# One core of Trainium2, a graph layer and a mixture of experts: the first loads and statistics are put in another order

## The chip, the core and the metric

The kernel runs on one core of one Trainium2 chip. The core has five engines that run at the same time and wait for each other by semaphores: TensorE (PE, matrix products; its weight loads are shown as PEld), VectorE (DVE), ScalarE (ACT), GpSimd (POOL) and SyncE (SP, which here only issues DMAs). Sixteen DMA engines move data between device memory (HBM) and the core's buffers. The metric is the device time of one execution in microseconds (us), lower is better. Three runs of the kernel before took 419.6 to 422.08 us, median 420.38.

## The reference

All arrays are float32 except the adjacency matrix (int32, half of its entries 1). N is 4096 nodes, D is 128 features. The kernel computes a hyperbolic graph attention layer on the normalised x, adds x, and puts a mixture of eight experts (two for each token) on top:

```
def _L0_gnn_ref(x, adj, k, W_gcn, W_att, a_att):
    logx = logmap0(x, c)
    Wx = logx[:, 1:] @ W_gcn
    tmp = concatenate([zeros((N, 1)), Wx], axis=1)
    fun7 = proj(expmap0(tmp, c), c)
    h_in = logmap0(fun7, c)
    h = h_in @ W_att
    e = h @ a_att[:F_] + (h @ a_att[F_:]).T
    att = softmax(where(adj > 0, e, MASK_FILL), axis=1)
    emb = proj(elu(att @ h), c)
    return expmap0(sigmoid(logmap0(emb, c)), c)
...
x = x + _L0_gnn_ref(_layernorm(x), adj, 1, W_gcn, W_att, a_att)
x = x + _L0_ffn_ref(_layernorm(x)[None], Wg, bg, W1, b1, W2, b2)[0]
```

Here logmap0 and expmap0 scale each row by a function of its norm and of its first entry (arccosh, cosh, sinh). So most of the layer ahead of the attention is row statistics and functions of one number a row.

## The kernel before

The 4096 nodes are 32 tiles of 128 rows (NT = 32, CH = 8 tiles make a quarter). x is held twice: `x` with nodes on the partitions, for the statistics, and `xT` with features on the partitions, for products. The kernel folds the small weights into one matrix first. TensorE makes three small products, each of which needs the one before it, copied by VectorE: W_att with a_att (L540, copied into `waq` at L1012), W_gcn with that (L542, copied at L1014 to L1018), and the centring of the layer norm with both (L545, copied into `vc` at L1020). Five small tensors come from memory for this: `waT`, `a2`, `wgT`, `waq` and `vraw`. `wgT` and `waq` are written to 127 partitions, the three others to 128. They share one semaphore, and L540 waits for all five.

Then come the feature products L550 (two instructions for each of the 32 tiles, eight groups of four tiles, each group in its own PSUM bank). For each group VectorE copies a column of logits (`take_logits`, L1025), and for each tile ScalarE squares and sums a row (`square_features`, L778). VectorE takes the row statistics of x (`bn_stats`, L1040), makes variances of them (L1047 to L1063), and then exchanges vectors of 32 numbers a partition with ScalarE: ScalarE gives a rough root by a logarithm and an exponential (L765), VectorE sharpens it by a Newton step (`newton`, L1004 to L1006). Six such exchanges follow each other; between them VectorE turns pieces of the adjacency matrix into 0/1 masks (`make_mask`, L1034). L1087 needs the sums of all 32 tiles' squares. At the end TensorE sums x with the weights found (L563), VectorE and ScalarE make the scaled rows `g`, and the attention products begin: L608 for the first block of 512 nodes, L596 for the seven others.

The adjacency matrix comes in 64 pieces of 1 MB (`raw`) into six buffers. SyncE issues the first six without a wait (L359), and each later one when the mask of the piece six before it is made (L362, L398). Of each block of eight pieces four serve one half of the block and four the other; a mask from the second block on can only be written when TensorE is done with that half of the block before.

All order is written out by hand: each engine's program is a list, and waits stand in it as written. SyncE's list begins with the five small tensors, then x and xT by quarters in turn, then `raw`.

Of the kernel before, what the change touches and what calls it, by code (L numbers as in the profile page):

```python
# [47 lines left out]
CH = NT // 4  # L48
# [42 lines left out]
def gnn_moe_kernel(nc, x_rows, xT_in, adjT, wg_in, wgT_in, wa_in, waT_in, a2_in, gate_in, bg_in, w1_in, b1_in, w2_in, b2_in, out):  # L91
# [4 lines left out]
    with ExitStack() as ctx:  # L96
        def sb(name, shape, dt=F32):
            return ctx.enter_context(nc.sbuf_tensor(name, shape, dt))

        def sem(name):  # L100
            return ctx.enter_context(nc.semaphore(name))
# [77 lines left out]
        vc = sb("vc", [P, 256])  # L179
# [34 lines left out]
        ps = [ctx.enter_context(nc.psum_tensor(f"ps{i}", [P, 512], F32)) for i in range(8)]  # L214

        s_small = sem("small_weights_in")
        s_x = [sem(f"x_in{c}") for c in range(4)]
# [5 lines left out]
        s_cdve = sem("centre_matrix")  # L224
# [3 lines left out]
        s_pw = sem("weight_products")  # L228
        s_pwc = sem("weight_products_copied")
# [115 lines left out]
        def _(sp):  # L345
# [1 line left out]
                b, h, k = n // NP, n % NP // GB, n % GB  # L347
                return adjT[GB * b + k, :, PW * h:PW * (h + 1)]

            sp.dma_start(waT[:], waT_in).then_inc(s_small, 16)  # L350
            sp.dma_start(a2[:], a2_in).then_inc(s_small, 16)
            sp.dma_start(wgT[0:DC, :], wgT_in).then_inc(s_small, 16)
            sp.dma_start(waq[0:DC, 0:D], wa_in).then_inc(s_small, 16)
            sp.dma_start(vraw[:, 0:DC], wg_in).then_inc(s_small, 16)
            for c in range(4):
                sp.dma_start(x[:, CH * c:CH * c + CH, :], x_rows[:, CH * c:CH * c + CH, :]).then_inc(s_x[c], 16)
                sp.dma_start(xT[:, 1024 * c:1024 * (c + 1)], xT_in[:, 1024 * c:1024 * (c + 1)]).then_inc(s_xT[c], 16)
            for n in range(RAWS):
                sp.dma_start(raw[:, n, :], piece(n)).then_inc(s_adj[n], 16)  # L359
# [392 lines left out]

        @block.scalar
        def _(act):
            act.preload_act_table_set("natural_log_exp_and_others")
            st = Steps(act, s_as)
            def root(o, v):

                return ((o, v, ACT.Ln, dict(scale=LN_SCALE)), (o, o, ACT.Exp, dict(scale=0.5, bias=nhalf[:])))

            def functions(st, ready, n, done, *ops):

                act.wait_ge(ready, n)
                for i, (o, a, f, kw) in enumerate(ops):
                    ins = act.activation(o, a, f, **kw)  # L765
                    if i < len(ops) - 1:
                        st.step(ins)
                    else:
                        ins.then_inc(done, 1)

            def square_features(first, last):

                for t in range(first, last):

                    act.wait_ge(s_fcd, t // 4 + 1)
                    if t >= 4:
                        act.wait_ge(s_fca, t - 3)
                    act.activation(sqj[:, t % 4, 0:DC], ps[t // 4][:, t % 4 * P:t % 4 * P + DC], ACT.Square,  # L778
                                   accum_out=vec[:, 19, t:t + 1]).then_inc(s_fca, 1)

            square_features(0, 16)
            functions(st, s_va, 1, s_av, *root(vec[:, 3:5, :], vec[:, 0:2, :]))
            square_features(16, 24)
            functions(st, s_va, 2, s_av, *root(vec[:, 7, :], vec[:, 6, :]))
            square_features(24, NT)
            functions(st, s_va, 3, s_av, (vec[:, 8, :], vec[:, 8, :], ACT.Ln, {}))
            functions(st, s_va, 4, s_av, *root(vec[:, 5, :], vec[:, 2, :]))
            functions(st, s_va, 5, s_av, (vec[:, 20, :], vec[:, 9, :], ACT.Exp, {}))
            functions(st, s_va, 6, s_av, (vec[:, 14, :], vec[:, 14, :], ACT.Ln, {}))
# [208 lines left out]
        def _(v):  # L998
            st = Steps(v, s_vs)
# [8 lines left out]

            v.wait_ge(s_const, 1)
            TS(center[:], ident[:], -1.0 / D, None, ALU.add).then_inc(s_cdve, 1)  # L1010
            v.wait_ge(s_pw, 1)
            v.tensor_copy(waq[0:DC, D:G], ps[0][0:DC, 0:1]).then_inc(s_pwc, 1)  # L1012
            v.wait_ge(s_pw, 2)
            v.tensor_copy(vraw[:, DC:P], ps[0][:, D:G]).then_inc(s_cdve, 1)  # L1014
            v.tensor_copy(vraw[:, P:P + D], ps[0][:, 0:D]).then_inc(s_pwc, 1)
            st.did(v.tensor_copy(wpost[:, D:G], ident[:, 0:1]))
            v.wait_ge(s_pwc, 2)
            st.did(v.tensor_copy(wpost[:, 0:D], vraw[:, P:P + D]))  # L1018
            v.wait_ge(s_pw, 3)
            v.tensor_copy(vc[:], ps[0][:, 0:256]).then_inc(s_pwc, 1)  # L1020

            def take_logits(i):

                v.wait_ge(s_ft, i + 1)
                v.tensor_copy(vec[:, 27, 4 * i:4 * i + 4],  # L1025
                              ps[i][:].rearrange("p (a c) -> p a c", a=4)[:, :, DC]).then_inc(s_fcd, 1)

            def make_mask(b, q, first=False):

                n = NP * b + q  # L1030
                v.wait_ge(s_adj[n % RAWS], 16 * (n // RAWS + 1))
                if not first:
                    v.wait_ge(s_at, 2 * b + (q // GB - 1))
                TS(mask[:, q, :], raw[:, n % RAWS, :], 0, None, ALU.is_gt).then_inc(s_mask, 1)  # L1034

            EV, OD = D // 2, DC - D // 2
            for c in range(4):
                v.wait_ge(s_x[c], 16)
                for t in range(CH * c, CH * c + CH):
                    st.did(v.bn_stats(bn[:, t, :], x[:, t, 1:D]))  # L1040
                    if t % CH == CH - 1 and c > 0:
                        take_logits(2 * c - 2)
                        take_logits(2 * c - 1)
            st.settle()
            mean_e, m2_e, mean_o, m2_o = (bn[:, :, i] for i in (1, 2, 4, 5))

# [14 lines left out]
            TS(vec[:, 1, :], vec[:, 18, :], NORM2_MIN, None, ALU.max).then_inc(s_va, 1)  # L1061
            st.settle()
            st.step(TT(vec[:, 11, :], vec[:, 17, :], x[:, :, 0], ALU.subtract))  # L1063
            take_logits(6)
            take_logits(7)
            v.wait_ge(s_va, 1)
            v.wait_ge(s_av, 1)
            newton(st, vec[:, 3:5, :], vec[:, 0:2, :], vt[:, 0:2, :])
# [4 lines left out]
            st.step(TS(vec[:, 6, :], vec[:, 24, :], 1.0, None, ALU.add))  # L1073
            STT(out=vec[:, 6, :], in0=vec[:, 24, :], scalar=-1.0, in1=vec[:, 6, :],
                op0=ALU.add, op1=ALU.mult).then_inc(s_va, 1)
            make_mask(0, 0, True)
            v.wait_ge(s_va, 2)
            v.wait_ge(s_av, 2)
            newton(st, vec[:, 7, :], vec[:, 6, :], vt[:, 0, :])
            TT(vec[:, 8, :], vec[:, 24, :], vec[:, 7, :], ALU.add).then_inc(s_va, 1)  # L1080
            st.did(v.reciprocal(vec[:, 26, :], vec[:, 4, :]))
            make_mask(0, 1, True)
            st.settle()
            v.wait_ge(s_av, 3)
# [591 lines left out]
```

## Time and profile before

| what | value |
|---|---|
| median of three runs | 420.38 us |
| profiled execution, device time | 420.84 us |
| its span in the trace | 419.1 us |
| TensorE busy | 335.3 us, 80% of the span |
| ScalarE, VectorE, GpSimd busy | 277.2, 263.7, 167.5 us |
| moved by DMA | 97.76 MB, mean 233 GB/s |
| first instruction of TensorE, L540 | 11.42 us |
| first attention product, L608 | 49.92 us |

The profile shows one execution. Its time line gives, for each instruction or group of equal ones, the start, the time it took, the engine, the line of the kernel, the tiles written and read, and in square brackets how long the engine had been idle and what ended the wait. The chain of waits is followed back from the last instruction: at each step to what released it, or to the instruction before it on the same engine. The share of the DMA is that of the busy time of all 16 engines. The granted clock (PEclk) is the share of TensorE's full clock that it was given: 1.00 is 2.4 GHz and 0.50 is 1.2 GHz.

### The profile page before, as it was taken

What the parts mean: (1) busy time and instruction counts of PE and PEld (TensorE: products, weight loads), DVE (VectorE), ACT (ScalarE), POOL (GpSimd) and SP (SyncE); (2) the same over time, 40 slices, a digit from 0 to 9 for tenths busy, and PEclk for the clock granted to TensorE, in tenths of its full rate; (3) what the DMA queues carried; (4) which work ended last, traced back from release to release, by engine and by line L of the source; (5) the groups of instructions that cost most, each with busy time, mean ns of one, the idle gap of its engine ahead of it and who ended that gap; (6) DMA issues with size and microseconds to landing.
All of it is one profiled execution on the core that took longest, in us unless ns stands there. A gap on an engine that the chain in (4) does not pass through costs nothing.

```text
span 419.1 us, 9299 instructions
## 1 busy us (share of the span) xinstructions
PE 335.3 (80%) x2196; PEld 293.6 (70%) x2197; DVE 263.7 (63%) x1099; ACT 277.2 (66%) x885; POOL 167.5 (40%) x241
## 2 busy tenths in 40 slices
PE   0732999999999999999962149989899999999600
PEld 0621777877778878787842049988899999999500
DVE  0589854558686888879568888565444444444145
ACT  1261943697989697878575526868788888988500
POOL 4000000000000181817277736888666665677600
PEclk9985899999896989698985558999999999999955
DMA  3999979999999999993921131233222222221189
GB/s 84 366 425 423 409 267 415 425 418 421 424 421 418 393 412 420 389 399 113 413 91 51 45 75 55 78 91 97 81 81 66 76 63 76 64 78 58 47 289 312
DMA packets 35212, 97.76 MB, mean 233 GB/s; under 512 B 5890, under 2 KB 20352, under 8 KB 26848
## 3 DMA queue, kind: packets, MB, share of 16 engines
q1 hardware_dynamic: 30720, 87.87, 54.9%
q0 software_dynamic: 4448, 9.39, 6.3%
q8 instruction: 17, 0.28, 0.3%
q14 instruction: 27, 0.22, 0.1%
HBM read 85.23 MB, written 12.01 MB: 232 GB/s over the span
## 4 chain that ended last, share of the span: by engine, by line
PE 70%; DVE 12%; DMA 8%; SPq 3%; issue 3%; ACT 2%; DVEq 0%; POOL 0%; POOLq 0%
PE ps L596 24%; PE ps L708 15%; PE ps L698 15%; PE ps L608 4%; DMA raw<-in_adjT 3%; PE ps L619 3%; PE ps L618 3%; DMA x<-in_x_rows 3%; PE ps L563 2%; PE ps L642 2%; PE ps L687 2%; DMA yplane<-planes 1%; DVE mask L1034 1%; PE ps L634 1%; DVE x L1639 1%
## 5 line engine op out<-in xcount | busy, mean ns | idle before, releaser
L596 PE MATMUL ps<-mask,g 128*128 128x512 f32 x448 | 116.2, 420 | 0.5 <-ACT mask L896 0.5
L596 PEld LDWEIGHTS ps<-mask,g 128*128 128x128 f32 x448 | 90.1, 204 | 20.8 <-ACT mask L896 0.8
L493 POOL TENSOR_TENSOR still<-nhalf 128x1 f32<-128x1 f32 x79 | 18.9, 239 | 197.2 <-DVE slot L1374 168.8
L932 ACT ACTIVATE hT<-ps,w1c 128x128 f32<-128x128 f32 x284 | 81.0, 368 | 12.9 <-PE ps L698 11.4
L698 PE MATMUL ps<-xsT,w1c 128*128 128x128 f32 x568 | 76.7, 279 | 4.7 <-issue 4.7
L508 POOL DMA_INDIRECT disp<-xrow,slot x64 | 71.7, 1120 | 18.3 <-issue 18.0
L708 PE MATMUL ps<-w,hT 128*128 x568 | 75.3, 276 | 0.2 <-issue 0.2
L515 POOL DMA_INDIRECT planes<-ys,yid x71 | 70.4, 992 | 12.3 <-issue 11.9
L1034 DVE TENSOR_SCALAR mask<-raw 128x2048 fp32r<-128x2048 int32 x57 | 69.1, 1221 | 9.6 <-PE ps L596 5.8
L698 PEld LDWEIGHTS ps<-xsT,w1c 128*128 128x128 f32 x568 | 70.2, 194 | 5.7 <-issue 5.6
L708 PEld LDWEIGHTS ps<-w,hT 128*128 128x128 f32 x568 | 68.9, 192 | 0.6 <-issue 0.4
L1534 DVE TENSOR_SCALAR w1c<-w1b 128x516 f32 x71 | 31.0, 437 | 38.8 <-issue 32.3
L1543 DVE TENSOR_TENSOR ya<-ps,b2c 128x128 f32<-128x128 f32 x71 | 20.6, 290 | 31.5 <-PE ps L708 25.2
L942 ACT ACTIVATE ys<-ya,xs 128x128 f32<-128x128 f32 x71 | 28.7, 405 | 13.5 <-DVE ya L1543 12.6
L948 ACT ACTIVATE xsT<-ps 128x128 f32<-128x128 f32 x71 | 20.7, 295 | 3.3 <-PE ps L687 3.3
L765 ACT ACTIVATE bv<-bv 128x4 f32<-128x4 f32 (+1 forms) x40 | 7.9, 198 | 20.0 <-DVE bv L1264 10.3
L687 PE MATMUL ps<-ident,xs 128*128 128x128 f32 x71 | 19.6, 283 | 1.6 <-DMA xs<-disp 1.3
L778 ACT ACTIVATE sqj<-ps 128x127 bf16<-128x127 f32 x32 | 8.3, 291 | 16.4 <-DVE vec L1025 16.3
L634 PE MATMUL ps<-ident,xrow 128*128 128x128 f32 x32 | 6.4, 334 | 15.9 <-DVE xrow L1431 15.9
L1537 DVE TENSOR_SCALAR b2c<-b2b 128x128 f32 x71 | 17.7, 249 | 0.0
L894 ACT ACTIVATE mask<-raw 128x2048 fp32r<-128x2048 int32 x7 | 13.4, 1911 | 4.6 <-PE ps L608 4.3
L634 PEld LDWEIGHTS ps<-ident,xrow 128*128 128x128 f32 x32 | 4.6, 169 | 16.9 <-DVE xrow L1431 16.3
(235 smaller groups left out, 492.6 us busy)
## 6 DMA issues: line engine op xcount, KB each, us to landing
raw<-in_adjT SPq DMA_DIRECT2D x64, 1024.0 KB, 10.3
xs<-disp SPq DMA_DIRECT2D x71, 65.0 KB
yplane<-planes SPq DMA_DIRECT2D x16, 256.0 KB, 5.5
x<-in_x_rows SPq DMA_DIRECT2D x4, 512.0 KB, 9.0
xT<-in_xT SPq DMA_DIRECT2D x4, 512.0 KB, 9.4
w1b<-in_w SPq DMA_DIRECT2D x1, 2048.0 KB, 9.5
w<-in_w SPq DMA_DIRECT2D x1, 2048.0 KB, 13.4
out<-x SPq DMA_DIRECT2D x8, 256.0 KB, 5.7
```

The lines of the kernel that those rows point to most:

```text
L508: pool.indirect_dma_start(disp, bass.IndirectOffsetOnAxis(slot[:, b % XR, i:i + 1], axis=0), xrow[:, b % XR, k, c, :], None).then_inc(s_sc ...
L515: pool.indirect_dma_start(planes, bass.IndirectOffsetOnAxis(yid[:, j:j + 1], axis=0), ys[:, j, :], None).then_inc(s_yo[j], 16)
L596: m = mmul(ps[par][:], g[:, k, HALF * h + a, :], edges[:, a], start=(h == 0 and a == 0 and k == 0), stop=(h == 1 and a == HALF - 1 and k = ...
L687: pe.transpose(turned_bank(j), xs[:, j, 0:D], ident[:]).then_inc(s_T, 1)
L698: m = mmul(ps[j % 2][:, k * P:(k + 1) * P], w1c[:, j % 4, k * P:(k + 1) * P], xsT[:, j % 4, :], start=True, stop=True)
L708: m = mmul(result_bank(j), hT[:, j % 4, k * P:(k + 1) * P], w2[:, bass.ds(e * H + k * P, P)], start=(k == 0), stop=(k == HK - 1))
L932: m = act.activation(hT[:, j % 4, k * P:(k + 1) * P], ps[j % 2][:, k * P:(k + 1) * P], ACT.Gelu, bias=w1c[:, j % 4, H + k:H + k + 1])
L942: act.activation(ys[:, j, :], ya[:, j % 2, :], ACT.Copy, scale=xs[:, j, D:D + 1]).then_inc(s_ys, 1)
L948: act.activation(xsT[:, j % 4, :], turned_bank(j), ACT.Copy).then_inc(s_Tc, 1)
L1034: TS(mask[:, q, :], raw[:, n % RAWS, :], 0, None, ALU.is_gt).then_inc(s_mask, 1)
L1534: TS(w1c[:, j % 4, :], w1bf[:, bass.ds(e * HB, HB)], 1.0, None, ALU.mult)
L1543: TT(ya[:, j % 2, :], result_bank(j), b2c[:, j, :], ALU.add).then_inc(s_ya, 1)
```

## The change

The change moves work and adds none. SyncE issues x in four quarters first, then xT in four quarters, then `raw` as before. The five small tensors are issued by ScalarE, at the head of its list. On VectorE the statistics of 24 tiles stand ahead of the first copy of the weights' steps, those of four tiles behind this copy, and those of the last four behind the copies of the second product. The columns of logits are taken later, two and two behind the variances and the first two roots' steps, and the last four together. On ScalarE the first root stands ahead of all squares; the squares of eight, eight and sixteen tiles follow behind the first root, the second and the logarithm.

```
             def piece(n):
...
-            sp.dma_start(waT[:], waT_in).then_inc(s_small, 16)
-            sp.dma_start(a2[:], a2_in).then_inc(s_small, 16)
-            sp.dma_start(wgT[0:DC, :], wgT_in).then_inc(s_small, 16)
-            sp.dma_start(waq[0:DC, 0:D], wa_in).then_inc(s_small, 16)
-            sp.dma_start(vraw[:, 0:DC], wg_in).then_inc(s_small, 16)
             for c in range(4):
                 sp.dma_start(x[:, CH * c:CH * c + CH, :], x_rows[:, CH * c:CH * c + CH, :]).then_inc(s_x[c], 16)
+            for c in range(4):
                 sp.dma_start(xT[:, 1024 * c:1024 * (c + 1)], xT_in[:, 1024 * c:1024 * (c + 1)]).then_inc(s_xT[c], 16)
...
         def _(act):
+            act.dma_start(waT[:], waT_in).then_inc(s_small, 16)
+            act.dma_start(a2[:], a2_in).then_inc(s_small, 16)
+            act.dma_start(wgT[0:DC, :], wgT_in).then_inc(s_small, 16)
+            act.dma_start(waq[0:DC, 0:D], wa_in).then_inc(s_small, 16)
+            act.dma_start(vraw[:, 0:DC], wg_in).then_inc(s_small, 16)
             act.preload_act_table_set("natural_log_exp_and_others")
...
-            square_features(0, 16)
             functions(st, s_va, 1, s_av, *root(vec[:, 3:5, :], vec[:, 0:2, :]))
-            square_features(16, 24)
+            square_features(0, 8)
             functions(st, s_va, 2, s_av, *root(vec[:, 7, :], vec[:, 6, :]))
-            square_features(24, NT)
+            square_features(8, 16)
             functions(st, s_va, 3, s_av, (vec[:, 8, :], vec[:, 8, :], ACT.Ln, {}))
+            square_features(16, NT)
...
+            def statistics(t0, t1):
+                v.wait_ge(s_x[t0 // CH], 16)
+                for t in range(t0, t1):
+                    st.did(v.bn_stats(bn[:, t, :], x[:, t, 1:D]))
+
+            for c in range(3):
+                statistics(CH * c, CH * c + CH)
             v.wait_ge(s_pw, 1)
             v.tensor_copy(waq[0:DC, D:G], ps[0][0:DC, 0:1]).then_inc(s_pwc, 1)
+            statistics(3 * CH, 3 * CH + CH // 2)
             v.wait_ge(s_pw, 2)
...
```

VectorE's list from the constant `center` to the variances, before. `waq`, `vraw`, `wpost` and `vc` are the copies of the weights' products, `bn` holds the statistics, and a copy into `vec` from `ps` is a column of logits:

```order
L1010 TENSOR_SCALAR center<-ident 128x128
L1012 COPY waq<-ps 127x1
L1014 COPY vraw<-ps 128x1
L1015 COPY vraw<-ps 128x128
L1016 COPY wpost<-ident 128x1
L1018 COPY wpost<-vraw 128x128
L1020 COPY vc<-ps 128x256
L1040 BN_STATS bn<-x 128x6 x16
L1025 COPY vec<-ps 128x4 x2
L1040 BN_STATS bn<-x 128x6 x8
L1025 COPY vec<-ps 128x4 x2
L1040 BN_STATS bn<-x 128x6 x8
```

The same place after the change:

```order
L1011 TENSOR_SCALAR center<-ident 128x128
L1031 BN_STATS bn<-x 128x6 x24
L1036 COPY waq<-ps 127x1
L1031 BN_STATS bn<-x 128x6 x4
L1039 COPY vraw<-ps 128x1
L1040 COPY vraw<-ps 128x128
L1041 COPY wpost<-ident 128x1
L1043 COPY wpost<-vraw 128x128
L1031 BN_STATS bn<-x 128x6 x4
L1046 COPY vc<-ps 128x256
L1051 TENSOR_TENSOR vec<-bn 128x32
```

All statistics now stand ahead of `vc`, and no column of logits is between them.

ScalarE's list from its start to the second exponential of one number a row, before. `sqj` is written by the squares, the others are roots and functions of `vec`:

```order
L755 ACT_TABLE_LOAD
L778 ACTIVATE sqj,vec<-ps 128x127 x16
L765 ACTIVATE vec<-vec 128x64
L765 ACTIVATE vec<-vec,nhalf 128x64
L778 ACTIVATE sqj,vec<-ps 128x127 x8
L765 ACTIVATE vec<-vec 128x32
L765 ACTIVATE vec<-vec,nhalf 128x32
L778 ACTIVATE sqj,vec<-ps 128x127 x8
L765 ACTIVATE vec<-vec 128x32 x2
```

And after the change, with the five issues at its head:

```order
L751 DMA waT<-in_w_attT 128x127
L752 DMA a<-in_a 128x1
L753 DMA wgT<-in_w_gcnT 127x128
L754 DMA waq<-in_w_att 127x128
L755 DMA vraw<-in_w_gcn 128x127
L756 ACT_TABLE_LOAD
L766 ACTIVATE vec<-vec 128x64
L766 ACTIVATE vec<-vec,nhalf 128x64
L779 ACTIVATE sqj,vec<-ps 128x127 x8
L766 ACTIVATE vec<-vec 128x32
L766 ACTIVATE vec<-vec,nhalf 128x32
L779 ACTIVATE sqj,vec<-ps 128x127 x8
```

The first root no longer has sixteen squares ahead of it; sixteen squares now come behind the logarithm.

SyncE's list after the change begins with the eight DMAs of x and xT and the first twelve of `raw`:

```order
L344 UNCONDITIONAL_BRANCH
L351 DMA x<-in_x_rows 128x1024 x4
L353 DMA xT<-in_xT 128x1024 x4
L355 DMA raw<-in_adjT 128x2048 x6
L358 DMA raw<-in_adjT 128x2048 x6
```

The five small tensors that stood ahead of x are gone from it.

## Rows read from the trace of the kernel before

**Rows 1.** The page, chain that ended last: share of the span by engine.

```profile
PE 70%; DVE 12%; DMA 8%; SPq 3%; issue 3%; ACT 2%; DVEq 0%; POOL 0%; POOLq 0%
```

**Rows 2.** Time line of SyncE's queue: start, us taken, line, what is issued.

```profile
1.71 0.33 SPq L352 DMA_DIRECT2D wgT<-in_w_gcnT  x1
2.08 1.76 SPq L353 DMA_DIRECT2D waq<-in_w_att  x1
3.89 2.92 SPq L354 DMA_DIRECT2D vraw<-in_w_gcn  x1
6.85 0.43 SPq L356 DMA_DIRECT2D x<-in_x_rows  x1
```

**Rows 3.** Windows: busy time of engines, granted clock, share of the DMA, GB/s.

```profile
core 0: us, PE busy (x) PEld busy (x) DVE busy (x) ACT busy (x) POOL busy (x), PEclk, DMA share, GB/s
...
3.50:5.00 1.50, 0.00 (x0) 0.00 (x0) 0.00 (x0) 0.00 (x0) 1.16 (x7) 1.00 0.07 20
5.00:7.00 2.00, 0.00 (x0) 0.00 (x0) 0.00 (x0) 0.00 (x0) 1.46 (x3) 1.00 0.07 22
...
11.00:13.00 2.00, 1.33 (x4) 1.00 (x4) 0.16 (x1) 0.00 (x0) 0.00 (x0) 1.00 0.97 299
...
28.00:38.00 10.00, 0.00 (x0) 0.00 (x0) 9.41 (x31) 3.83 (x25) 0.00 (x0) 0.52 1.01 420
```

**Rows 4.** DMA view of 3.6 to 6.6 us: packets and bytes moved.

```profile
DMA packets 128, 0.07 MB, mean 22 GB/s; under 512 B 1, under 2 KB 128, under 8 KB 128
```

**Rows 5.** DMA issues by line: count, KB each, median us to landing.

```profile
raw<-in_adjT SPq DMA_DIRECT2D x64, 1024.0 KB, 10.3
...
x<-in_x_rows SPq DMA_DIRECT2D x4, 512.0 KB, 9.0
xT<-in_xT SPq DMA_DIRECT2D x4, 512.0 KB, 9.4
...
disp<-spare POOLq DMA_DIRECT2D x1, 455.0 KB, 6.9
```

**Rows 6.** GpSimd's dispatch (L508): landing in 144 to 164 us, then 210 to 224.

```profile
DMA to landing us min/median/max: 5.7/6.0/7.4
...
DMA to landing us min/median/max: 2.3/2.3/3.4
```

**Rows 7.** Time line of TensorE, 10 to 58 us.

```profile
11.42 0.59 PE L540 MATMUL ps<-a,waT 128*127 128x1 f32 x2 [11.42 <-DMA vraw<-in_w_gcn]
...
15.24 7.04 PE L550 MATMUL ps<-vc,xT 128*128 128x128 f32 x48 [0.52 <-DVE vc L1020]
...
49.92 7.59 PE L608 MATMUL ps<-mask,g 128*128 128x512 f32 x32
```

**Rows 8.** Time line of VectorE, 14 to 58 us.

```profile
14.76 0.42 DVE L1020 COPY vc<-ps 128x256 f32<-128x256 f32 x1 [1.05 <-PE ps L545]
...
18.71 0.16 DVE L1025 COPY vec<-ps 128x4 f32<-128x4 f32 x1 [0.39 <-PE ps L550]
18.95 1.64 DVE L1040 BATCH_NORM_STATS2 bn<-x 128x6 f32<-128x127 f32 x8
...
23.18 0.20 DVE L1047 TENSOR_TENSOR vec<-bn 128x32 f32<-128x32 f32 x1
...
26.14 0.55 DVE L1004 RECIPROCAL vt<-vec 128x64 f32<-128x64 f32 x1
...
28.40 1.22 DVE L1034 TENSOR_SCALAR mask<-raw 128x2048 fp32r<-128x2048 int32 x1
...
32.03 0.18 DVE L1087 TENSOR_SCALAR vec<-vec 128x32 f32<-128x32 f32 x1
...
57.62 3.50 DVE L1034 TENSOR_SCALAR mask<-raw 128x2048 fp32r<-128x2048 int32 x3 [2.96 <-PE ps L608]
```

**Rows 9.** Time line of ScalarE: squares of tiles 0 and 7.

```profile
18.36 0.28 ACT L778 ACTIVATE sqj<-ps 128x127 bf16<-128x127 f32 x1 [16.29 <-DVE vec L1025]
...
20.12 0.32 ACT L778 ACTIVATE sqj<-ps 128x127 bf16<-128x127 f32 x1
```

More of the change, by code:

```diff
@@ L1010, in _ @@
             TS(center[:], ident[:], -1.0 / D, None, ALU.add).then_inc(s_cdve, 1)
[L1011 to L1020, printed above, removed]
             def take_logits(i):
@@ L1036, in _ @@
             EV, OD = D // 2, DC - D // 2
-            for c in range(4):
-                v.wait_ge(s_x[c], 16)
-                for t in range(CH * c, CH * c + CH):
+            def statistics(t0, t1):
+                v.wait_ge(s_x[t0 // CH], 16)
+                for t in range(t0, t1):
                     st.did(v.bn_stats(bn[:, t, :], x[:, t, 1:D]))
-                    if t % CH == CH - 1 and c > 0:
-                        take_logits(2 * c - 2)
-                        take_logits(2 * c - 1)
+            for c in range(3):
+                statistics(CH * c, CH * c + CH)
+            v.wait_ge(s_pw, 1)
+            v.tensor_copy(waq[0:DC, D:G], ps[0][0:DC, 0:1]).then_inc(s_pwc, 1)
+            statistics(3 * CH, 3 * CH + CH // 2)
+            v.wait_ge(s_pw, 2)
+            v.tensor_copy(vraw[:, DC:P], ps[0][:, D:G]).then_inc(s_cdve, 1)
+            v.tensor_copy(vraw[:, P:P + D], ps[0][:, 0:D]).then_inc(s_pwc, 1)
+            st.did(v.tensor_copy(wpost[:, D:G], ident[:, 0:1]))
+            v.wait_ge(s_pwc, 2)
+            st.did(v.tensor_copy(wpost[:, 0:D], vraw[:, P:P + D]))
+            statistics(3 * CH + CH // 2, NT)
+            v.wait_ge(s_pw, 3)
+            v.tensor_copy(vc[:], ps[0][:, 0:256]).then_inc(s_pwc, 1)
             st.settle()
@@ L1063, in _ @@
             st.step(TT(vec[:, 11, :], vec[:, 17, :], x[:, :, 0], ALU.subtract))
-            take_logits(6)
-            take_logits(7)
+            take_logits(0)
+            take_logits(1)
             v.wait_ge(s_va, 1)
@@ L1075, in _ @@
                 op0=ALU.add, op1=ALU.mult).then_inc(s_va, 1)
+            take_logits(2)
+            take_logits(3)
             make_mask(0, 0, True)
@@ L1081, in _ @@
             st.did(v.reciprocal(vec[:, 26, :], vec[:, 4, :]))
+            for i in range(4, 8):
+                take_logits(i)
             make_mask(0, 1, True)
```

## The prediction

> **What bounds the kernel now.** I read the chain of waits first. By its shares the kernel is bound by TensorE over most of the span [rows 1]; the change works only on the first 50 us, in which TensorE is mostly waiting. So the question is one number: when the first attention product (L608) can start, now 49.92 us [rows 7]. Behind that point everything shifts with it. The next masks wait for TensorE's first half (the three masks at 57.62 sat idle 2.96 us for L608 [rows 8]), and the `raw` loads behind them (L398) reuse the buffers that these masks read, so from here on TensorE paces the loads too, whenever they began. A start of attention that comes d us earlier or later moves the end by d.
>
> The profiled execution took 420.84 us (span 419.1); the three runs shown have the median 420.38. I sum against 420.84 and take half a microsecond off for the median.
>
> Back from 49.92 the timeline gives a chain in four pieces. (1) L540, TensorE's first instruction, waits to 11.42 us for the five small weights [rows 7]. (2) Three small products with VectorE copies between them lead to `vc` (copied at 14.76, L1020) and to the feature products L550 at 15.24 [rows 7, 8]. (3) VectorE's statistics of x, then roots on ScalarE and Newton steps, to L1087 at 32.03 [rows 8]. (4) From there to L608: 49.92 - 32.03 = 17.9 us, which the change leaves alone.
>
> **Why the small weights land at 11.42.** SyncE's queue shows two odd issues, 1.76 us for `waq` and 2.92 us for `vraw`, beside 0.33 to 0.43 for its neighbours [rows 2]. The DMA windows say why: from 3.5 to 7 us the 16 engines are 0.07 busy and move 20 to 22 GB/s [rows 3], against 420 GB/s and 1.01 when all work. One engine of sixteen (0.06) is at work. `wgT` and `waq` are written to 127 partitions; such a DMA is not spread. In the 3.0 us window there are 128 packets with 0.07 MB [rows 4]: one packet a row of 512 bytes, 3.0 / 128 = 23 ns each. Two tensors are 254 packets and 6.0 us on this one engine, and x, issued behind them, waits too.
>
> **The change part by part.**
>
> *Issue.* SyncE gives up five issues, so x goes out near 0.8 us and not at 6.85 [rows 2]: 6 us earlier for x, xT and the first six pieces of `raw`. None of this is on the chain by itself: x waits for nobody that matters now, and VectorE's own wait for x in this stretch is under 1 us. It frees the chain only if the weights land as early as now.
>
> *The weights on ScalarE's queue.* Their own issue time costs nothing: ScalarE's first work that matters is a root some 6 us behind the weights. What counts is what the one engine now has beside the 254 small packets. Until now these went first and alone. The last weight then lands when the engine has done everything: start at about 2.0 us; 14 DMAs, 10.49 MB at the 420 GB/s of 28 to 38 us [rows 3], 25.0 us; 254 small packets, 6.0 us; the spare rows that GpSimd writes, 455 KB [rows 5] at the same rate, 1.1 us; the 8 packets each of the three other weights, about 0.6 us; 0.8 us to land (an estimate; the last weights' packets should end near 3.5 + 6.0 = 9.5 and L540 starts at 11.42, with the spare rows between). Sum 35.5 us: **24.1 us later than 11.42**.
>
> That no trace row shows two queues of hardware DMAs at once makes this the unknown of the sum. Its nearest row is GpSimd's dispatch, one large packet an engine and a semaphore write: it lands in 6.0 us beside SyncE's `raw` loads and in 2.3 us without them [rows 6]. So a second queue is not served after the first one's backlog (`raw` takes 10.3 us to land), nor untouched by it: two packets cost 3.7 us, 1.8 each, part of it a fixed depth. The lower end is that a stream waits once and then flows: 11.4 to 15 us for the landing. The upper end is a turn for every packet with the loads at the 299 GB/s of 11 to 13 us [rows 3] while x and xT come: 4.19 MB then take 14.0 and not 10.0 us, landing 39.5. I take the turn for every packet, because both queues' packets are single rows (128 packets for 127 rows) and a dispatch's two packets are held up more than one packet of `raw` (8192 bytes, 0.31 us) could do.
>
> *Statistics ahead of the weights' steps.* 24 tiles of `bn_stats` move in front of L1012's wait, 8 into the gaps while TensorE makes the next product. Those 8 (1.64 us for eight, 0.82 for four) go four by four into VectorE's waits for L542 and L545, the latter 1.05 us of idle time ahead of L1020 [rows 8], so `vc` is ready as long after L540 as now: 15.24 - 11.42 = 3.8 us. When the weights are late this cover is more than enough.
>
> *The chain after the weights, counted from L540.* Now: L550 +3.8, the steps behind the statistics (from L1047) at 23.18 are +11.8, the Newton step L1004 at 26.14 is +14.7, L1087 at 32.03 is +20.6, L608 +38.5 [rows 7, 8]. Changed: these steps follow `vc` at +3.8 and take 2.35 to +6.1; the second column of logits needs TensorE's eighth tile and comes, as now, at 18.71 - 11.42 = +7.3 [rows 8]; L1004 follows at +7.6, 7.1 us sooner than now. Then 2.3 us to the mask, with two more copies of logits (0.25) in front: mask at +10.1 (now +17.0). Here ScalarE takes over: 32 squares at (20.12 - 18.36) / 7 = 0.25 us each [rows 9] now stand behind the roots. Eight run from +7.5 to +9.5, the second root to +10.6, eight to +12.6, a logarithm to +12.9, the last sixteen to +17.0. VectorE is at +14.2 and waits some 2.8 us for them: L1087's step comes at +17.1, not +20.6. **3.5 us are gained**, half of what the statistics gave. L563 and the masks from there on are as now; in 28 to 38 us the granted clock was 0.52 [rows 3], nearly all of it the lower of the two levels, 1.2 GHz, with TensorE idle; it will idle some 10 us again there, so I leave the products of that stretch as they are.
>
> *Sum.* 420.84 + 24.1 - 3.5 = 441.4; less 0.5 for the median: **441 us**, slower by 4.9%. Two numbers decide: the landing of the last weight, and 3.5.
>
> **The rivals.**
>
> *A: the turn for every packet*, as above, 441; with its bounds of 33.5 (no spare rows, no landing time) to 39.5 us for the landing, 439 to 445.
>
> *B: turns of many packets.* If the engine takes a batch of small packets before it turns, 254 are through in four or five turns, and between them stand as many DMAs of x with 512 KB / 420 GB/s = 1.25 us each: the weights land 5 to 6 us later than now, 16.5 to 17.5. Less the 3.5, the time is 421.9 to 423.4 on the same basis, 422 for the median. For it: the dispatch's packets wait only 3.7 us. Against it: as above. The Trainium skill gives such a rule (DMA: Bandwidth & Descriptors, section Queues, rings and completion order): an engine goes round its queues by whole packets, each of some 9 to 17 descriptors, at most 64. Were a row one descriptor of such a packet, the time would be B's; in the window of 128 packets for 127 rows a packet is one row [rows 4], which makes the same rule lead to A. The same page (section Issuing engines are not separate DMA queues) says that queues of several issuers share the 16 engines and only issue time is saved, usually little; rows 2 put that saving at 6 us for x, but for the weights at none.
>
> *C: the weights aren't held up (not slower).* If ScalarE's queue comes first on that engine, or its stream is let through after one wait at its start, which x's first packets can't lengthen, the weights land at 11.4 as now. Then only the 3.5 us count: 417.3, 417 for the median. It decides below a landing of 14.9 us, the point where delay and gain cancel. For it: the weights are issued at the same 0.8 us as x, with an empty engine. Against it: x's first four DMAs are issued within 2 us and fill it.
>
> *That the change doesn't do what it says* comes to C with nothing gained: were the squares to delay L1087 by another 3.5 us, 420.4. I count it in C and B.
>
> **How the numbers follow.** A 0.71, B 0.14, C 0.12, other 0.03. A measurement of this kernel tells about 0.5% from no change, some 2 us. C is faster, B lies around the border of same and slower, A is slower: faster 0.13, same 0.09, slower 0.78. A alone holds 439 to 445. To leave out no more than 2 in 10 the range must take in B: 420 to 446, and it leaves out C.
>
> **What would show it.** In the changed profile TensorE's first product waits for a DMA of the weights: A near 35 us, B near 17, C near 11. The DMA windows from 2 to 30 us are full in A, and x and xT land before 20 us with VectorE idle behind its 24 `bn_stats`. VectorE's wait for ScalarE's squares shows as 2 to 3 us ahead of L1095. L608 starts near 70 us in A, 35 us behind the first product whichever case holds. The forecast is wrong if the weights land early, or if the distance from the first product to L608 isn't near 35.

## The result, and the profile after

The changed kernel takes **443.45 us** (median; 442.85 to 444.05) where the kernel before, on the same chip, takes 420.88. The ratio is 1.054, 95% interval 1.051 to 1.058: 22.6 us are lost. The forecast was 441.0. The profiled execution has a span of 441.5 us, against 419.1 before, 22.4 more.

The time line of TensorE's first 80 us answers to [rows 7] (L536, L546 and L604 are L540, L550 and L608 of before):

```profile
37.98 0.58 PE L536 MATMUL ps<-a,waT 128*127 128x1 f32 x2 [37.98 <-DMA vraw<-in_w_gcn]
38.82 0.80 PE L538 MATMUL ps<-waq,wgT 127*128 127x129 f32 x2 [0.25 <-DVE waq L1036]
...
41.80 9.95 PE L546 MATMUL ps<-vc,xT 128*128 128x128 f32 x64 [0.52 <-DVE vc L1046]
...
72.54 7.57 PE L604 MATMUL ps<-mask,g 128*128 128x512 f32 x32
```

The first product waits for a DMA of the weights until 37.98, not 11.42: 26.56 us later. From there to the first attention product it is 72.54 - 37.98 = 34.56 us, not 38.50: 3.94 less. The attention begins 22.62 us later.

The issues at the head of ScalarE's list (start, us taken):

```profile
0.79 0.41 ACTq L751 DMA_DIRECT2D waT<-in_w_attT  x1
...
1.71 0.55 ACTq L753 DMA_DIRECT2D wgT<-in_w_gcnT  x1
2.29 7.59 ACTq L754 DMA_DIRECT2D waq<-in_w_att  x1
9.91 23.09 ACTq L755 DMA_DIRECT2D vraw<-in_w_gcn  x1
33.03 1.28 ACT L756 ACT_TABLE_LOAD   x1 [33.03 <-issue]
```

And those of SyncE, which answer to [rows 2]:

```profile
0.79 2.02 SPq L351 DMA_DIRECT2D x<-in_x_rows  x4
2.85 2.25 SPq L353 DMA_DIRECT2D xT<-in_xT  x4
5.13 5.88 SPq L355 DMA_DIRECT2D raw<-in_adjT  x6
```

SyncE has all its fourteen DMAs out by 11 us. ScalarE sits on its own issues: `vraw`'s takes 23.09 us (2.92 before), and the engine comes to its table load at 33.03.

What the DMA engines did is shown by the DMA view of three windows, 8 to 32, 20 to 30 and 34 to 38 us. Its columns are the queue, packets, MB and the share of 16 engines; q1 is SyncE's queue, q10 ScalarE's, q0 GpSimd's:

```profile
q1 hardware_dynamic: 1521, 8.65, 95.2%
q0 software_dynamic: 128, 0.47, 5.7%
q10 hardware_dynamic: 92, 0.05, 0.6%
...
q1 hardware_dynamic: 574, 4.18, 100.7%
q10 hardware_dynamic: 33, 0.02, 0.6%
...
DMA packets 143, 0.08 MB, mean 21 GB/s; under 512 B 25, under 2 KB 141, under 8 KB 141
...
q10 hardware_dynamic: 140, 0.07, 5.7%
```

From 8 to 32 us an engine got, in the mean, 1521 / 16 = 95 packets of SyncE's queue, and ScalarE's queue 92 in all. From 20 to 30 it is 36 to 33: one small packet in 10 / 33 = 0.30 us. At 34 us SyncE's queue has 3 packets left and ScalarE's 140. Some two dozen of these are `vraw`'s, whose rows are 508 bytes (25 packets of the window are under 512 B). The windows of the same trace:

```profile
core 0: us, PE busy (x) PEld busy (x) DVE busy (x) ACT busy (x) POOL busy (x), PEclk, DMA share, GB/s
2.00:4.00 2.00, 0.00 (x0) 0.00 (x0) 0.29 (x1) 0.00 (x0) 1.59 (x9) 1.00 0.82 217
4.00:6.00 2.00, 0.00 (x0) 0.00 (x0) 0.84 (x5) 0.00 (x0) 1.35 (x8) 1.00 0.90 326
6.00:8.00 2.00, 0.00 (x0) 0.00 (x0) 1.57 (x9) 0.00 (x0) 0.84 (x1) 1.00 0.93 359
...
8.00:16.00 8.00, 0.00 (x0) 0.00 (x0) 2.46 (x13) 0.00 (x0) 0.00 (x0) 1.00 1.02 307
...
12.00:14.00 2.00, 0.00 (x0) 0.00 (x0) 0.00 (x0) 0.00 (x0) 0.00 (x0) 1.00 1.06 313
14.00:16.00 2.00, 0.00 (x0) 0.00 (x0) 0.00 (x0) 0.00 (x0) 0.00 (x0) 1.00 1.04 250
...
28.00:32.00 4.00, 0.00 (x0) 0.00 (x0) 0.00 (x0) 0.00 (x0) 0.00 (x0) 1.00 0.98 407
...
34.00:38.00 4.00, 0.02 (x1) 0.02 (x1) 0.00 (x0) 0.31 (x1) 0.00 (x0) 1.00 0.07 21
```

From 34 to 38 us the share is 0.07, one engine of sixteen, at 21 GB/s, as in [rows 3].

VectorE's time line answers to [rows 8] (L1031 is `bn_stats`, L1036 the first copy, L1015 a column of logits, L1095 the step that needs all squares):

```profile
7.22 3.24 DVE L1031 BATCH_NORM_STATS2 bn<-x 128x6 f32<-128x127 f32 x16 [0.43 <-DMA x<-in_x_rows]
38.61 0.16 DVE L1036 COPY waq<-ps 127x1 f32<-127x1 f32 x1 [28.15 <-PE ps L536]
...
41.32 0.42 DVE L1046 COPY vc<-ps 128x256 f32<-128x256 f32 x1 [0.27 <-PE ps L541]
41.66 0.20 DVE L1051 TENSOR_TENSOR vec<-bn 128x32 f32<-128x32 f32 x1
...
45.62 0.16 DVE L1015 COPY vec<-ps 128x4 f32<-128x4 f32 x1 [1.41 <-PE ps L546]
...
55.10 0.18 DVE L1095 TENSOR_SCALAR vec<-vec 128x32 f32<-128x32 f32 x1 [1.92 <-ACT sqj L779]
```

VectorE has the statistics of 24 tiles by 10.5 us and then waits 28.15 us for the product of the weights.

Last, the chain that ended last, by engine (as [rows 1]) and the head of its shares by line:

```profile
PE 44%; ACT 19%; DVE 19%; DMA 9%; issue 4%; ACTq 2%; SPq 1%; DVEq 0%; POOL 0%; POOLq 0%
PE ps L694 14%; PE ps L704 14%; DMA vraw<-in_w_gcn 6%; PE ps L604 3%; PE ps L592 3%; DVE mask L1024 3%; ACT xrow L870 2%; PE ps L559 2%; ACT te L855 2%; ACT L852 2%; ACT sqj L847 2%; ACT vec L858 2%; ACT L860 2%; ACTq L754 2%; PE ps L683 2%
```

The wait for the weights is now on it, as two lines: `vraw`'s DMA with 6% and the issue L754 with 2%.

### The profile page after: what moved, and what is told of

Same layout as the page of the kernel before. It is cut to its first block, busy times and chain, and to the rows that moved or that the text cites. A ratio compares the mean times of both kernels' runs of the same rounds, so it can differ in the third digit from the quotient of the medians.

```text
span 441.5 us, 9299 instructions
## 1 busy us (share of the span) xinstructions
PE 330.0 (75%) x2196; PEld 290.0 (66%) x2197; DVE 262.9 (60%) x1099; ACT 276.8 (63%) x885; POOL 166.0 (38%) x241
## 4 chain that ended last, share of the span: by engine, by line
PE 44%; ACT 19%; DVE 19%; DMA 9%; issue 4%; ACTq 2%; SPq 1%; DVEq 0%; POOL 0%; POOLq 0%
PE ps L694 14%; PE ps L704 14%; DMA vraw<-in_w_gcn 6%; PE ps L604 3%; PE ps L592 3%; DVE mask L1024 3%; ACT xrow L870 2%; PE ps L559 2%; ACT te L855 2%; ACT L852 2%; ACT sqj L847 2%; ACT vec L858 2%; ACT L860 2%; ACTq L754 2%; PE ps L683 2%
## 5 line engine op out<-in xcount | busy, mean ns | idle before, releaser
L592 PE MATMUL ps<-mask,g 128*128 128x512 f32 x448 | 108.0, 398 | 5.5 <-ACT mask L897 5.5
L592 PEld LDWEIGHTS ps<-mask,g 128*128 128x128 f32 x448 | 83.9, 190 | 24.2 <-ACT mask L897 6.7
L694 PE MATMUL ps<-xsT,w1c 128*128 128x128 f32 x568 | 78.2, 282 | 4.7 <-issue 4.7
L504 POOL DMA_INDIRECT disp<-xrow,slot x64 | 70.7, 1104 | 18.3 <-issue 18.0
L694 PEld LDWEIGHTS ps<-xsT,w1c 128*128 128x128 f32 x568 | 71.5, 198 | 5.7 <-issue 5.6
L704 PEld LDWEIGHTS ps<-w,hT 128*128 128x128 f32 x568 | 69.8, 194 | 0.3 <-issue 0.2
L536 PE MATMUL ps<-a,waT 128*127 128x1 f32 x2 | 0.6, 362 | 38.0 <-DMA vraw<-in_w_gcn 38.0
L536 PEld LDWEIGHTS ps<-a,waT 128*127 128x127 f32 x2 | 0.5, 312 | 37.7 <-DMA vraw<-in_w_gcn 37.7
L766 ACT ACTIVATE bv<-bv 128x4 f32<-128x4 f32 (+1 forms) x40 | 7.9, 199 | 24.4 <-DVE bv L1317 10.5
## 6 DMA issues: line engine op xcount, KB each, us to landing
xT<-in_xT SPq DMA_DIRECT2D x4, 512.0 KB, 13.1
```

The lines of the kernel that those rows point to most:

```text
L504: pool.indirect_dma_start(disp, bass.IndirectOffsetOnAxis(slot[:, b % XR, i:i + 1], axis=0), xrow[:, b % XR, k, c, :], None).then_inc(s_sc ...
L592: m = mmul(ps[par][:], g[:, k, HALF * h + a, :], edges[:, a], start=(h == 0 and a == 0 and k == 0), stop=(h == 1 and a == HALF - 1 and k = ...
L694: m = mmul(ps[j % 2][:, k * P:(k + 1) * P], w1c[:, j % 4, k * P:(k + 1) * P], xsT[:, j % 4, :], start=True, stop=True)
L704: m = mmul(result_bank(j), hT[:, j % 4, k * P:(k + 1) * P], w2[:, bass.ds(e * H + k * P, P)], start=(k == 0), stop=(k == HK - 1))
```

## The experiments

The theory is case A: the engine that holds the 254 small packets takes one packet from each queue in turn, and the last weight lands when that engine has done SyncE's fourteen DMAs too. Rivals for the 22.6 us: the new orders on VectorE and ScalarE, a delay that goes with the small packets' own number or bytes, or the blocked issue of `vraw`. "Landing" below is the start of the first product, "distance" the time from there to the first attention product. Both come from one execution of each kernel: before and e6, whose queues are the same, land at 11.42 and 12.03, so half a microsecond of landing tells nothing.

**The orders without the queues (e1), and the queues without the orders (e2).** The edit of e1 on the changed kernel, whose removal on ScalarE mirrors it:

```
+            sp.dma_start(waT[:], waT_in).then_inc(s_small, 16)
...
+            sp.dma_start(vraw[:, 0:DC], wg_in).then_inc(s_small, 16)
             for c in range(4):
                 sp.dma_start(x[:, CH * c:CH * c + CH, :], x_rows[:, CH * c:CH * c + CH, :]).then_inc(s_x[c], 16)
```

> The changed kernel, but the five small tensors stand at the head of SyncE's queue again, ahead of x. If the turn-taking on one DMA engine is the whole loss, the first product L540 of before (L536 here) starts near 11.4 us again. The 24 bn_stats that stand ahead of the first copy must then wait for x, which is issued behind the weights: the third quarter lands near 16, the copy comes near 18 and not 12, and the 3.9 us that the new order gained are lost to it: 422 to 424 us. If the new order of VectorE and ScalarE is worth its 3.9 us wherever the weights stand: 417. If the new order itself costs: above 426.

Measured: 423.72 us, ratio 1.013 (1.005 to 1.021). e2 is the kernel before with the diff's first two pieces alone (SyncE's and ScalarE's issues):

> The kernel before, with the issues alone changed: x in four quarters, then xT, from SyncE, the five small tensors from ScalarE. Theory of the turns: the weights land near 38 us as in the changed kernel, L608 comes some 37.7 us later (38.5 less the waits for x and xT that are gone): 445 to 448 us, 2 to 4 us more than the changed kernel. If the loss came from the order of VectorE and ScalarE: near 421.

Measured: 445.94 us, ratio 1.063 (1.058 to 1.068); landing 37.61, distance 37.39. So the queues alone cost more than the whole change, and the orders don't cause the loss. But e1 shows that they bring nothing either where x comes behind the weights, as its time line says, of TensorE first and VectorE below:

```profile
12.52 0.58 PE L541 MATMUL ps<-a,waT 128*127 128x1 f32 x2 [12.52 <-DMA vraw<-in_w_gcn]
18.70 0.80 PE L543 MATMUL ps<-waq,wgT 127*128 127x129 f32 x2 [5.60 <-DVE waq L1036]
...
13.89 4.70 DVE L1031 BATCH_NORM_STATS2 bn<-x 128x6 f32<-128x127 f32 x24 [10.79 <-DMA x<-in_x_rows]
18.51 0.14 DVE L1036 COPY waq<-ps 127x1 f32<-127x1 f32 x1
```

The product is done at 13.1 us, but its copy stands behind 24 `bn_stats` of an x that has just come, and TensorE idles 5.60 us for it.

**ScalarE's new order alone (e6).** The last piece of the diff on ScalarE, on the kernel before:

```
-            square_features(0, 16)
             functions(st, s_va, 1, s_av, *root(vec[:, 3:5, :], vec[:, 0:2, :]))
-            square_features(16, 24)
+            square_features(0, 8)
...
-            square_features(24, NT)
+            square_features(8, 16)
             functions(st, s_va, 3, s_av, (vec[:, 8, :], vec[:, 8, :], ACT.Ln, {}))
+            square_features(16, NT)
```

> The kernel before with one thing changed: ScalarE's first root stands ahead of all squares and the squares follow as eight, eight and sixteen. Queues, loads and VectorE's list are as before. My theory: alone this brings nothing and costs, since VectorE still comes to the roots late while the last sixteen squares (4 us) now stand behind the logarithm: about 422 to 424. Rival: the squares fit into ScalarE's waits, and the time stays at 420.5 within a microsecond. In both L540 stays at 11.4 us.

Measured: 424.45 us, ratio 1.007 (1.003 to 1.011), 0.45 us above the range given; distance 42.12, that is 3.62 more than before, and VectorE's wait for the squares accounts for it:

```profile
36.86 0.18 DVE L1087 TENSOR_SCALAR vec<-vec 128x32 f32<-128x32 f32 x1 [3.51 <-ACT sqj L778]
```

The roots ahead of the squares are a loss alone, as VectorE comes to the roots no sooner.

**Fewer large packets beside the weights (e5).** SyncE waits for the weights before it issues `raw`:

```
+            sp.wait_ge(s_small, 16 * 5)
             for n in range(RAWS):
                 sp.dma_start(raw[:, n, :], piece(n)).then_inc(s_adj[n], 16)
```

> The changed kernel, but SyncE waits for the five small tensors ahead of the first raw piece, so that only the eight DMAs of x and xT, 64 packets an engine, are in its queue beside them. Theory of the turns: the small packets that are left when xT is in run alone at 23 ns each; the weights land at 22 to 25 us and not at 38, L604 follows 34.6 us later at 57 to 59: 427 to 431 us. If ScalarE's queue has a fixed lag, or the two 127-row DMAs are slow by themselves beside any traffic: the first product stays near 38 and the time near 443.

Measured: 427.66 us, ratio 1.018 (1.015 to 1.020); landing 22.51, distance 35.03. Of the 26.56 us 15.5 go with six DMAs that have nothing to do with the weights. What is left is the same pattern behind x and xT, as its window of 18 to 20 us shows:

```profile
18.00:20.00 2.00, 0.00 (x0) 0.00 (x0) 0.00 (x0) 0.69 (x1) 0.00 (x0) 1.00 0.10 24
```

**Half of the small packets (e10).** wgT is written as 112 and 15 partitions, waq as before (the wait of the first product counts the added DMA, here and below):

```
-            act.dma_start(wgT[0:DC, :], wgT_in).then_inc(s_small, 16)
+            act.dma_start(wgT[0:112, :], wgT_in[0:112, :]).then_inc(s_small, 16)
+            act.dma_start(wgT[112:DC, :], wgT_in[112:DC, :]).then_inc(s_small, 16)
```

> The changed kernel, but wgT alone is written as 112 and 15 partitions and so spread over the engines; waq stays one DMA of 127 rows on one engine. This halves the small packets of that engine from 254 to about 135. Theory of a turn for every packet: some 120 small packets still go one by one between the large ones of SyncE's queue, which lasts to about 33 us, so the first product only gains the part that ran alone behind it: it starts at 33 to 35 us, and the time is 439 to 441. Rival, that the delay goes with the number or the bytes of the small packets: half of the 26.6 us are gone, first product near 25, 430.

Measured: 439.55 us, ratio 1.044 (1.037 to 1.051):

```profile
35.68 0.58 PE L536 MATMUL ps<-a,waT 128*127 128x1 f32 x2 [35.68 <-DMA vraw<-in_w_gcn]
```

Half of the packets gone saves 2.3 us of 26.6; the rival had foretold 13. (The landing is 0.7 above the range given, the time within it.) The delay hangs on what SyncE has queued, as long as enough small packets are left to alternate with: some 135 here, against 112 large ones.

**Both tensors spread (e3), and the same by SyncE ahead of x (e4).** e3 adds the same split of `waq`; e4 has the seven DMAs at the head of SyncE's list instead:

```
+            act.dma_start(waq[0:112, 0:D], wa_in[0:112, :]).then_inc(s_small, 16)
+            act.dma_start(waq[112:DC, 0:D], wa_in[112:DC, :]).then_inc(s_small, 16)
```

> The changed kernel, with wgT and waq loaded in two DMAs each (112 partitions and 15), still from ScalarE. If the loss is that 254 packets on one engine take turns with SyncE's packets, the same packets over 16 engines are 40 a queue: 40 turns of 0.18 us behind a start at 2 us, the weights land at 10 to 11 us, the 24 bn_stats end near 10.5, L604 near 45.5: 415.5 to 417.5 us. If ScalarE's queue is served late as a whole, beside or behind SyncE's fourteen DMAs, spreading changes little: 435 to 443.

Measured: 419.95 us, ratio 0.999 (0.996 to 1.003), landing 15.62, distance 33.89. The loss is gone, but the landing is 5 us later than I expected, and so the time is too.

> The changed kernel, with wgT and waq in two DMAs each as in the run before, and all seven small DMAs at the head of SyncE's queue. Turns: the weights land by 5 us, x starts near 3.5 us and its third quarter lands near 8, the 24 bn_stats end near 9.6 and set the first copy; L604 near 44: 413.5 to 416 us. If what the seven issues cost SyncE (0.4 us each, 2.9) delays x as much as it gains: no better than the run before, 416 to 418.

Measured: 420.99 us, ratio 1.002 (0.999 to 1.004). A miss. The landing is early, at 5.34, but the copy of the product into `waq` stands behind 24 `bn_stats`, for which the third quarter of x came only at 12.95:

```profile
12.97 1.63 DVE L1033 BATCH_NORM_STATS2 bn<-x 128x6 f32<-128x127 f32 x8 [0.59 <-DMA x<-in_x_rows]
14.53 0.14 DVE L1038 COPY waq<-ps 127x1 f32<-127x1 f32 x1
```

I had put x at the full rate, which did not hold: VectorE waited for its first quarter to 9.21. I had also left out the 455 KB of spare rows that GpSimd writes in those microseconds.

**The spare rows later (e7 on e3, e8 on e4, e12 on the changed kernel).** The edit is one wait:

```
+            pool.wait_ge(s_xT[3], 16)
             pool.dma_start(disp[E * REGION:, :].rearrange("(e p) r -> p e r", p=P), spare).then_inc(s_spare, 16)
```

> The run e3 (wgT and waq spread, from ScalarE) with GpSimd's write of the spare rows held back until xT is in. In e3 the weights' packets were through by 13 us and landed at 15.6, and x's and xT's packets of 8 to 15 us took up to twice their 0.16 us while the spare rows were written. If that write is the cause, the weights land at 10 to 11.5, L604 at 44.5 to 45.5: 415 to 417 us. If the slow stretch is the loads' own start: as e3, 420.

Measured: 416.76 us, ratio 0.992 (0.989 to 0.994), landing 12.33, distance 35.27. The time is within the range given; the landing (10 to 11.5) and the start of attention (47.60, given 44.5 to 45.5) are not.

> The run e4 (wgT and waq spread, at the head of SyncE's queue) with the spare rows held back until xT is in. If their write slowed x in 6 to 16 us, x's third quarter lands near 9 and not at 12.95, the 24 bn_stats end near 10.5, L604 near 44.5: 414.5 to 416.5 us. If not: as e4, 421.

Measured: 417.35 us, ratio 0.992 (0.989 to 0.995), above the range given. The copy into `waq` comes at 13.81, 0.7 us sooner than in e4; the third quarter of x came at 11.66 and not near 9. But VectorE no longer waited for it:

```profile
9.19 4.70 DVE L1034 BATCH_NORM_STATS2 bn<-x 128x6 f32<-128x127 f32 x24 [6.09 <-DMA x<-in_x_rows]
```

The 24 `bn_stats` run without a gap from 9.19, when the first quarter is in, and e4's began at 9.21. So the late first quarter of x sets this copy, with the spare rows moved or not; why it takes 5.2 us to land stays open. Both versions are faster than either kernel, against before by 0.8%: small, but both intervals end below 1.

> The changed kernel, but GpSimd waits for the last quarter of xT before it writes the spare rows. If this write was what held the loads at 250 to 318 GB/s from 9 to 15 us, SyncE's loads end 1 to 2 us sooner and the first product starts at 36 to 37 us, time 441.5 to 442.5. If the slow stretch belongs to x and xT themselves, the first product stays at 38 and the time at 443.5.

Measured: 443.27 us, ratio 1.052 (1.044 to 1.059), landing 37.51. The time is that of the changed kernel, and a landing 0.47 us sooner tells nothing (e2, with the queues of the changed kernel, has 37.61). Its windows:

```profile
8.00:16.00 8.00, 0.00 (x0) 0.00 (x0) 2.31 (x12) 0.00 (x0) 0.00 (x0) 1.00 1.02 401
...
12.00:14.00 2.00, 0.00 (x0) 0.00 (x0) 0.00 (x0) 0.00 (x0) 0.00 (x0) 1.00 1.06 429
14.00:16.00 2.00, 0.00 (x0) 0.00 (x0) 0.00 (x0) 0.00 (x0) 0.00 (x0) 1.00 1.03 431
...
24.00:28.00 4.00, 0.00 (x0) 0.00 (x0) 0.00 (x0) 0.00 (x0) 0.00 (x0) 1.00 1.01 365
28.00:32.00 4.00, 0.00 (x0) 0.00 (x0) 0.00 (x0) 0.00 (x0) 0.00 (x0) 1.00 0.70 295
```

The slow stretch does belong to the write: 12 to 16 us now runs at 430 and not at 313 and 250 GB/s, and 24 to 28 at 365 and not 422. My reading, which no run tests by itself, is that a landing that waits for everything gains little when the write only comes at another time. In e7, where the landing is near 12 us, the same move brings 3.3 us (15.62 to 12.33).

**The late issue of `vraw` (e11).** Its line stands ahead of those of `wgT` and `waq`:

> The changed kernel with vraw issued ahead of wgT and waq on ScalarE's queue, so that its issue no longer waits for room behind their 254 small packets. If the late issue of vraw (it ended at 33 us) made the first product 2.5 us later than I forecast, the product starts at 35 to 36 us. If only the work queued on the one engine counts, it stays at 37 to 38, with vraw landed long before. Time 441 or 443.5.

Measured: 442.86 us (one execution), landing 38.11, now on `waq`, whose issue is the one that is held (17.82 us):

```profile
38.11 0.59 PE L536 MATMUL ps<-a,waT 128*127 128x1 f32 x2 [38.11 <-DMA waq<-in_w_att]
```

So the late issue of `vraw` is not the cause. That a blocked issue is a sign of the full queue is inferred from this.

**One queue, the weights behind x (e9).** SyncE issues the five tensors between x and xT:

```
                 sp.dma_start(x[:, CH * c:CH * c + CH, :], x_rows[:, CH * c:CH * c + CH, :]).then_inc(s_x[c], 16)
+            sp.dma_start(waT[:], waT_in).then_inc(s_small, 16)
...
+            sp.dma_start(vraw[:, 0:DC], wg_in).then_inc(s_small, 16)
             for c in range(4):
```

> The changed kernel, but SyncE issues the five small tensors itself, between x and xT: the same packets, behind x as well, in one queue. Without turns between queues the one engine works off x (32 packets), then 254 small ones in 6.0 us, then xT: the weights land at 14 to 16 us, L604 at 49 to 51: 419 to 422 us. If it is their place behind x that costs, and not the second queue: 435 or more.

Measured: 422.61 us, ratio 1.005 (1.002 to 1.008), landing 16.88, distance 34.31: later than the 14 to 16 us expected, and 0.6 us slower than the range. The same unspread packets, early on, with no second queue to alternate with, cost 5.5 us of landing and not 26.6.

What comes behind the start of attention stays within 367.8 to 370.0 us in all but e4. The profiled executions of e4, e5, e7 and e8 were the longest of their kernels (424.62, 429.01, 419.25 and 420.18 us), so their spans lie above the medians given. In us, from the profiled execution of each:

| kernel | landing | attention starts | distance | span | span - start |
|---|---|---|---|---|---|
| before | 11.42 | 49.92 | 38.50 | 419.1 | 369.2 |
| after | 37.98 | 72.54 | 34.56 | 441.5 | 369.0 |
| e1, orders alone | 12.52 | 52.06 | 39.54 | 421.2 | 369.1 |
| e2, queues alone | 37.61 | 75.00 | 37.39 | 443.4 | 368.4 |
| e3, both spread | 15.62 | 49.51 | 33.89 | 418.0 | 368.5 |
| e4, spread, SyncE first | 5.34 | 50.37 | 45.03 | 422.8 | 372.4 |
| e5, `raw` later | 22.51 | 57.54 | 35.03 | 427.2 | 369.7 |
| e6, ScalarE's order | 12.03 | 54.15 | 42.12 | 422.2 | 368.1 |
| e7, e3 and spare late | 12.33 | 47.60 | 35.27 | 417.4 | 369.8 |
| e8, e4 and spare late | 5.35 | 48.32 | 42.97 | 418.3 | 370.0 |
| e9, one queue | 16.88 | 51.19 | 34.31 | 419.6 | 368.4 |
| e10, one spread | 35.68 | 69.73 | 34.05 | 437.5 | 367.8 |
| e11, `vraw` first | 38.11 | 72.89 | 34.78 | 441.1 | 368.2 |
| e12, spare late | 37.51 | 71.54 | 34.03 | 441.4 | 369.9 |

## Why the prediction came out, and where it missed

**What bounds, and the shift.** "A start of attention that comes d us earlier or later moves the end by d" held in size: 22.62 us later at the start, 22.4 in the span. The reason given for it, that TensorE paces everything from there, is only half of it. The windows of before and of after, 100 to 150 and 150 to 200 us, in this order:

```profile
100.00:150.00 50.00, 49.46 (x221) 39.03 (x219) 38.75 (x143) 42.47 (x103) 4.15 (x4) 0.90 1.01 412
150.00:200.00 50.00, 50.00 (x235) 40.20 (x235) 40.71 (x174) 42.22 (x112) 26.17 (x22) 0.86 0.87 345
```

```profile
100.00:150.00 50.00, 47.96 (x218) 37.94 (x216) 35.17 (x106) 42.18 (x100) 0.00 (x0) 1.00 1.01 421
150.00:200.00 50.00, 47.23 (x242) 37.86 (x243) 40.94 (x175) 42.06 (x111) 19.69 (x17) 0.97 1.01 414
```

Before, TensorE is busy nearly throughout at mean granted clocks of 0.90 and 0.86 (a mixture of 2.4 GHz and stretches at 1.2). After, it has 1.00 and 0.97, almost all 2.4 GHz, but is idle 2 and 2.8 of 50 us, with the DMA engines full at 421 and 414 GB/s. What ended the idle time stands with the group of the attention products of the seven later blocks, before and after:

```profile
L596 PE MATMUL ps<-mask,g 128*128 128x512 f32 x448 | 116.2, 420 | 0.5 <-ACT mask L896 0.5
L592 PE MATMUL ps<-mask,g 128*128 128x512 f32 x448 | 108.0, 398 | 5.5 <-ACT mask L897 5.5
```

The same 448 products are busy 8.2 us less after the change, and the idle time ahead of them, which masks made by ScalarE ended, is 5.0 us more. So TensorE did not pace everything after the change: ScalarE's masks held it too, and the chain that ended last goes through ScalarE with 19% of the span where it was 2%. The loads of `raw` don't show as the reason, full as the DMA engines were: they were as full from 100 to 150 us before, and in the whole changed run the engines that make masks waited for `raw` once, 0.2 us. That shift and span agree to 0.2 us is luck as far as the forecast goes. It took neither effect into account, and no run here took them apart or shows what made ScalarE late.

**The landing.** The mechanism was right, the term was mis-sized: 35.5 us forecast, 37.98 measured, and this is the step that failed. The count of turns was near: 112 large packets were to be matched one for one, and at 34 us, with some two dozen of the 140 packets left being `vraw`'s, about 138 of the 254 small ones had gone. The completion write that ends each DMA (128 packets for 127 rows in [rows 4]) and GpSimd's 128 packets, 8 an engine, were not counted; with them an estimate gives 112 + 14 + 8 = 134. The sum is the same either way, as it takes all 254 at one price. That price was close: 512 bytes at 21 GB/s are 24 ns, 23 in the forecast.

What was too cheap is "10.49 MB at the 420 GB/s". From 2 to 8 us the windows show 217, 326 and 359 GB/s, 301 in the mean, which costs 6 x (1 - 301 / 420) = 1.7 us. And the spare rows cost more than their bytes: from 8 to 16 us total traffic runs at 307 GB/s, and in e12, where the write comes later, at 401: another 8 x (1 - 307 / 401) = 1.9 us above the 1.1 in the sum. Together that is 3.6 us, more than the 2.5 missing, so other terms must have been too dear. This split is an estimate from the windows; no run shows it, and e12's landing did not come clearly sooner. The upper end of 39.5, made with 299 GB/s, held the measured value.

**Packets, one row each.** The reading of [rows 4] is borne out by the 95 turns to 92 packets, which also settles the rivals. B, turns of many packets, would have put the landing at 17 and C at 11.4; neither occurred. The Trainium skill (DMA: Bandwidth & Descriptors, section Queues, rings and completion order) says that an engine goes round its queues by whole packets. By that rule, with one 512-byte row a packet, the alternation follows, and the trace agrees with its 33 small packets in 10 us. The argument from GpSimd's dispatch [rows 6] pointed to the same side but did not say how much, and wasn't needed.

**Why one engine.** The Trainium skill (DMA: Bandwidth & Descriptors, section Why a DMA increments its semaphore by 16 and not by 1) has a DMA use the largest number of engines up to 16 that divides the rows on both sides, so 127 rows take one, 112 sixteen and 15 fifteen. The trace agrees: a share of 0.07 at 21 GB/s with 127 rows, and e3, where only that count was changed, lands 22.4 us earlier. How many engines the two parts took there is not shown.

**The distance.** 3.5 us were forecast, 3.94 came. The difference is within what one execution tells: e9 to e12, with these orders, have distances of 34.0 to 34.8. VectorE's wait for the squares was forecast at 2.8 and measured 1.92; the second column of logits came at 45.62 - 37.98 = 7.6, forecast 7.3, and L1095 at 55.10 - 37.98 = 17.1, as forecast. What is left over lies behind it: 72.54 - 55.10 = 17.4, where the forecast kept 17.9. Whose gain it is the runs tell in part: the earlier x alone shortens the distance by 1.1 (e2), both orders together by another 2.83 (37.39 to 34.56), and ScalarE's order alone lengthens it by 3.62 (e6). VectorE's order alone was not run. My count gave one sum for all of it and did not part them.

**Issue.** "x goes out near 0.8 us" held, x and xT were there before 20 us, and none of it was on the path, as forecast. The blocked issue on ScalarE was not forecast. No cost of it shows beside the late landing: ScalarE's next work, the first root, waited for VectorE until 43.89 us.

## What to carry to other kernels

Before small tensors are moved to another issuer "beside" large loads, look at how many engines each DMA uses (a share of 1/16 and an issue that takes microseconds are the signs), and count its packets on that engine against what the other queue will hold: with a turn for each packet, a load of 0.06 MB waits for the whole queue beside it. Make the rows a count that spreads (112 and 15 for 127) before asking which queue is best. And a change of order is worth what the loads around it make of it: the same two orders lengthened the distance by 1.0 us where x came late (e1) and shortened it by 2.8 where it came early (e2 to the changed kernel).

## What was not expected of the hardware

- An issue on ScalarE's queue held the engine 23.09 us, and 17.82 us where another tensor stood last; SyncE's fourteen large DMAs, 10.49 MB, were issued in 10.2 us.
- Beside one write of 455 KB by GpSimd, total traffic fell to 313 and 250 GB/s from some 430 with the write moved. Where the first product waits for little else, moving it away brought 3.3 us of landing and 3.2 us of time (419.95 to 416.76, e3 to e7).
- TensorE's granted clock over 100 to 200 us was 0.86 to 0.90 before and 0.97 to 1.00 after, with TensorE busy 99% of the time and more before and idle 4 to 6% of it after.
